# A Mamba scan on one core: one POOL product behind a later input product, one projection a state earlier, one product a place later

## The chip, the core and the metric

The kernel runs on one core of a Trainium2 chip. The metric is the device time of one execution in microseconds. TensorE is called PE, VectorE DVE, ScalarE ACT, GpSimd POOL and SyncE SP, as in the profile.

## What is computed

Layer 0 of the reference is a bidirectional Mamba block over 8 sequences of 768 tokens; layer 1 is attention and a mixture of experts. The change touches layer 0 alone, whose heart is this, for 512 channels and 16 states:

```python
dbl = xc @ xp
dt, Bm, Cm = (dbl[..., :DTR], dbl[..., DTR:DTR + DS], dbl[..., DTR + DS:])
delta = jax.nn.softplus(dt @ dw + db)
def step(h, t):
    d_t, B_t, C_t, x_t = t
    dA = jnp.exp(d_t[..., None] * A)
    h = dA * h + (d_t * x_t)[..., None] * B_t[:, None, :]
    y = jnp.einsum('bds,bs->bd', h, C_t)
```

It is done for two layers, two token orders (`blk`) and two directions, and a layer norm follows the sum of the two directions.

## The kernel before

**Chunks and rounds.** A sequence is cut into two chunks of 384 tokens, so a stage (a layer, an order, a direction) has 16 chunks, and there are 8 stages: 128 rounds, one chunk each. Stages alternate between forward and backward (`back`). A round of `cur` works off its 16 states `s` in turn. Beside that it prepares the next chunk `nxt` (its projections and `delta`), begins the one after (`nn`: its input projection and convolution) and closes the one before (`prv`: output projection and, where `prv` is of a backward stage, the layer norm). Each engine has its program written out by hand, in `round_`, and waits on counting semaphores; tables of numbers at the top of the file say in which state a piece stands. In this text (s, c) is channel block c (of 4) in state s, and "backward round" means one whose `prv` is of a backward stage: 62 of the 128 (15, and one more behind the second stage of a layer, twice each; the last chunk of a layer is closed by `end`). The other 66 are called forward rounds.

**A state.** POOL makes `dbx = du * B` (line 599; four buffers, so it may run ahead until the scan of state s - 4 is done). ACT makes `a_bank = exp(delta * A)` for each c (line 974; two banks, so `make_a` of one waits for the scan two before it). DVE scans `hs = a*hs + dbx` (line 1097), four a state; after the first scan of state s it multiplies state s - 1 by C (line 1043, `hc`), which PE has spread over the partitions into `c_bank` (line 631, `widen_c`). PE sums `hc` over the states in `y_bank` by products with the identity (line 645, `add_state`); the DVE product of state s needs the sum of state s - 2 to be done. For states 1 and 11 (`POOL_C`) POOL multiplies by C in place of DVE (`times_c`, line 540, C by a DMA into `c_wide`), and for state 1 it adds the skip term (`add_skip`, line 528); ACT may read the step projection of the next chunk only behind that (`skip_added`).

**Beside the states,** as the tables set it before. The low projection `xc @ xp` of `nxt` stands on PE in state 2 (`PE_LOW`, line 702, into the second prep bank). ACT takes it in state 3 (`ACT_LOW`, `keep_low`): line 869 to `low`, line 871 cast to `bc_parts`, then after c = 3 the first x projection of `nn` (lines 812 and 815). The step projections stand in states 3 and 4 (`PE_STEP`, line 712), each read twice by ACT (lines 860, 861). POOL makes `T1` (line 557, twice), `delta` (562) and `du = delta * xc` (567, `POOL_DU`, state 12) for `nxt`. In state 13 of a backward round POOL normalises (`close`, line 575, `POOL_NORM`), and ACT, behind its (13, 0), waits for that and applies weight and bias (line 951, twice, `ACT_AFFINE`) before it makes (13, 1). PE convolves block 3 in state 13 (line 689), on a bank that ACT seeds behind (13, 1) (line 842). In state 14 POOL subtracts the second rounded part from `low` (line 548) and ACT casts what is left (line 879).

In the round in which `nn` is the first chunk of a stage, POOL also makes the diagonals of the convolution's taps (`set_taps`, in state 3).

Of the kernel before, what the change touches and what calls it, by code (L numbers as in the profile page):

```python
# [34 lines left out]
NLOW = DT0 + DTR  # L35


PE_LOW = 2
PE_STEP = {3: (0, 1), 4: (2, 3)}
PE_OUT = {5: 0, 6: 1}  # L40
PE_VAR = 9
PE_C_FIRST = range(2, 10)
PE_X_FIRST = (1,)
PE_X = {1: (0,), 7: (1,), 8: (2,), 9: (3,)}
PE_CONV = {10: 0, 11: 1, 12: 2, 13: 3}
PE_Z = {14: (0, 1), 15: (2, 3)}

ACT_SILU, ACT_AHEAD = 1, 0
ACT_LOW, ACT_CAST = 3, (11, 14)
ACT_STEP = {4: (0, 1), 5: (2, 3)}  # L50
ACT_U, ACT_W, ACT_LN, ACT_V = 6, 7, 8, 9
ACT_OUT = {6: 0, 7: 1}
ACT_SQUARE, ACT_RSTD, ACT_AFFINE = 8, 10, 13
ACT_X_LATE = 3
ACT_X = {ACT_X_LATE: (0,), 9: (1, 2), 10: (3,)}
ACT_SEED = {10: 0, 11: 1, 12: 2, 13: 3}
ACT_CONV = {11: 0, 12: 1, 13: 2, 14: 3}
ACT_HALO = 14
ACT_SKIP = {14: (0, 1), 15: (2, 3)}

POOL_C = (1, 11)
POOL_SUB, POOL_T1 = (6, 14), (8, 10)
POOL_DELTA, POOL_DU = 11, 12
POOL_NORM, POOL_FINAL = 13, 15
POOL_TAPS, POOL_ROWS = 3, 11

# [100 lines left out]
def mamba(nc, X, ident, eps5, w):  # L167
    with ExitStack() as ctx:
# [331 lines left out]
        def _(pool):  # L500
# [23 lines left out]
            def add_skip(ch):  # L524
                k = POOL_C[0]
                pool.wait_ge(skip_made.sem, skip_made.at(ch.g, MC))
                pool.wait_ge(pool_cmul_done.sem, pool_cmul_done.at(ch.g, 1))
                nc.gpsimd.tensor_tensor(hc[:, k % 2], hc[:, k % 2], tmp[:, :, :], ALU.add).then_inc(skip_added.sem, 1)
# [7 lines left out]
            def times_c(ch, k):  # L536
                pool.wait_ge(c_loaded.sem, c_loaded.at(ch.g, 16 * pool_products(k + 1)))
                pool.wait_ge(scan_done.sem, scan_done.at(ch.g, MC * (k + 1)))
                pool.wait_ge(y_added.sem, y_added.at(ch.g, k - 1))
                nc.gpsimd.tensor_tensor(hc[:, k % 2], hs[:, k % 2, :, 1:], wide(c_wide[:, :]), ALU.mult  # L540
                                        ).then_inc(pool_cmul_done.sem, 1)
# [51 lines left out]
            def round_(cur, nxt, nn, prv):  # L593
                g = cur.g
                pool.wait_ge(du_ready.sem, du_ready.at(g, 1))
                for s in range(DS):
                    pool.wait_ge(b_loaded[s % SLOTS].sem, b_loaded[s % SLOTS].at(g, 16 * (s // SLOTS + 1)))
                    pool.wait_ge(scan_done.sem, scan_done.at(g, MC * (s - 3)))
                    nc.gpsimd.tensor_tensor(dbx_buffer(cur, s)[:, :, 1:], du[:, cur.half], wide(b_wide[:, s % SLOTS, :]), ALU.mult  # L599
                                            ).then_inc(dbx_ready.sem, 1)  # L600
                    if s - 2 in POOL_C:
                        times_c(cur, s - 2)
                    if s - 2 == POOL_C[0]:
                        add_skip(cur)
                    prepare(s, nxt)
                    if prv is not None:
                        close(s, prv)
                    if cur.first and s == POOL_ROWS:
                        centre_w_out(cur)
                    if nn.first and s == POOL_TAPS:  # L610
                        set_taps(nn)
# [8 lines left out]
        def _(pe):  # L620
# [4 lines left out]
            def widen_c(ch, s):  # L625
                if s == 0:
                    pe.wait_ge(split_step.sem, split_step.at(ch.g, 5))
                if s in POOL_C:
                    return
                pe.wait_ge(cmul_done.sem, cmul_done.at(ch.g, vector_products(s)))  # L630
                nc.tensor.matmul(c_bank[:, 0:HALF], pick[:, s:s + 1].broadcast_to([NLOW, P]), bc_parts[:, ch.half, :],  # L631
                                 start=True, stop=True).then_inc(c_ready.sem, 1)
# [135 lines left out]
            def round_(cur, nxt, nn, prv):  # L768
                for s in range(DS):
                    if s in PE_C_FIRST:  # L770
                        widen_c(cur, s)
                    if s in (POOL_C[0] + 1, POOL_C[0] + 2):
                        add_state(cur, s - 2)
                    beside(s, cur, nxt, nn, prv)
                    if s not in PE_C_FIRST:
                        widen_c(cur, s)
                    if s == 0 and prv is not None:
                        add_state(prv, DS - 1)
                    if s > POOL_C[0] + 1:
                        add_state(cur, s - 1)  # L780
# [9 lines left out]
        def _(act):  # L790
# [73 lines left out]
            def keep_low(ch):  # L864
                g, half = ch.g, ch.half
                act.wait_ge(low_made.sem, low_made.at(g, 1))
                act.wait_ge(split_step.sem, split_step.at(g, 0))
                act.wait_ge(b_stored.sem, b_stored.at(g, 0))
                nc.scalar.copy(low[:, :], LOWB[0:NLOW]).then_inc(low_kept.sem, 1)
                act.wait_ge(c_ready.sem, c_ready.at(g - 1, 0))  # L870
                nc.scalar.copy(bc_parts[:, half, :], LOWB[0:NLOW]).then_inc(split_step.sem, 1)

# [81 lines left out]
            def start(c0, c1):  # L954
                make_decay(c0)
                for s in range(DS):
                    take_x(s, c0)
                    seed(s, c0, None)
                for s in range(DS):
                    if s == ACT_SILU:  # L960
                        silu(c0, None)
                    take_x(s, c1)
                    seed(s, c1, None)
                    if s == ACT_LOW:
                        keep_low(c0)
                    prepare(s, c0)
                    prepare_later(s, c0)
                    if s == DS - 1:
                        for m in range(MC):
                            read_z(c0, m)  # L970
# [6 lines left out]
            def round_(cur, nxt, nn, prv):  # L977
                g = cur.g
                act.wait_ge(delta_ready.sem, delta_ready.at(g, 1))
                act.wait_ge(decay_step.sem, decay_step.at(cur.stage, 2))  # L980
                for s in range(DS):
                    for c in range(MC):
                        n = s * MC + c
                        if n not in AHEAD:
                            act.wait_ge(scan_done.sem, scan_done.at(g, n - 3 if n - 2 in AHEAD else n - 1))
                            make_a(cur, n).then_inc(a_ready.sem, 1)
                        if c == (3 if s == ACT_SILU else 0):
                            if s == 0 and prv is not None:
                                for m in (2, 3):
                                    read_z(cur, m)  # L990
                            if s == ACT_AHEAD:
                                act.wait_ge(z_read.sem, z_read.at(g, MC))
                                if prv is None:
                                    act.wait_ge(close_free.sem, close_free.at(g - 1, CLOSE))
                                for ahead in AHEAD:
                                    make_a(cur, ahead).then_inc(a_ahead.sem, 1)
                            if s == 0 and nxt.first:
                                make_decay(nxt)
                            if s == ACT_SILU:
                                silu(nxt, cur)  # L1000
                            if s != ACT_X_LATE:
                                take_x(s, nn)
                            if prv is not None:
                                normalise(s, prv)
                            prepare(s, nxt)
                            if s == DS - 1:
                                for m in (0, 1):
                                    read_z(nxt, m)
                        if c == 1:
                            if s == ACT_LOW:  # L1010
                                keep_low(nxt)
                            if prv is not None:
                                close(s, prv)
                            seed(s, nn, prv)
                            prepare_later(s, nxt)
                        if c == 3 and s == ACT_X_LATE:
                            take_x(s, nn)
                        if c == (3 if s == ACT_SILU else 2):
                            if s > 0:
                                save_carry(cur, s - 1)  # L1020
                            elif prv is not None:
                                save_carry(prv, DS - 1)
                        if c == (0 if s == ACT_SILU else 2):
                            put_carry(cur, s + 1) if s < DS - 1 else put_carry(nxt, 0)
# [713 lines left out]
```

## Time and profile before

| what | value |
|---|---|
| median of 3 runs | 12088.02 us (12086.94 to 12089.92) |
| the profiled execution | 12090.3 us |
| its span, first to last instruction | 12088.5 us |
| DVE busy | 10884.6 us (90%) |
| PE busy | 10981.4 us (91%) |
| ACT busy | 8712.2 us (72%) |
| POOL busy | 8968.5 us (74%) |
| mean granted clock of TensorE | 0.976 |

The span holds the loading of the tokens, the 128 rounds (up to some 10665 us), and then attention and experts. In the rounds nearly all scans and products of DVE follow each other without a pause, so a round is read by its few gaps on DVE: which instruction waited, how long, and what released it. "Busy" of PE is modelled. A timeline merges equal instructions that follow each other (x4 is four of them, and the duration is that of all four); the scans overlap their neighbours by some 0.08 us, so a product starts 0.08 us before the scan ahead of it is over.

### The profile page before, as it was taken

What the parts mean: (1) busy time and instruction counts of PE and PEld (TensorE: products, weight loads), DVE (VectorE), ACT (ScalarE), POOL (GpSimd) and SP (SyncE); (2) the same over time, 40 slices, a digit from 0 to 9 for tenths busy, and PEclk for the clock granted to TensorE, in tenths of its full rate; (3) what the DMA queues carried; (4) which work ended last, traced back from release to release, by engine and by line L of the source; (5) the groups of instructions that cost most, each with busy time, mean ns of one, the idle gap of its engine ahead of it and who ended that gap; (6) DMA issues with size and microseconds to landing.
All of it is one profiled execution on the core that took longest, in us unless ns stands there. A gap on an engine that the chain in (4) does not pass through costs nothing. (4 is left out here: it accounts for less than half of the span.)

```text
span 12088.5 us, 144834 instructions
## 1 busy us (share of the span) xinstructions
PE 10981.4 (91%) x30070; PEld 5426.6 (45%) x30070; DVE 10884.6 (90%) x11428; ACT 8712.2 (72%) x16649; POOL 8968.5 (74%) x3404
## 2 busy tenths in 40 slices
PE   7999999999999999989999999999999999977899
PEld 3444444444444444444444444444444444434577
DVE  6999999999999999989999999999999999955333
ACT  6777777877777778777777778777777778731232
POOL 5888888888888888878888888888888888820000
PEclk9999999999999999999999999999999999987999
DMA  2111111111111211111111111121111211110000
GB/s 63 49 51 47 53 57 53 52 56 56 51 50 48 60 51 54 55 50 55 49 51 48 57 56 54 52 60 50 51 50 48 62 52 54 53 32 0 4 9 10
DMA packets 446019, 578.53 MB, mean 48 GB/s; under 512 B 89504, under 2 KB 426320, under 8 KB 445152
## 3 DMA queue, kind: packets, MB, share of 16 engines
q1 hardware_dynamic: 445152, 569.40, 16.4%
q14 instruction: 620, 5.08, 0.1%
q8 instruction: 247, 4.05, 0.1%
HBM read 518.84 MB, written 50.38 MB: 47 GB/s over the span
## 5 line engine op out<-in xcount | busy, mean ns | idle before, releaser
L1097 DVE TENSOR_TENSOR_SCAN hs<-a_bank,dbx 128x384 f32<-128x384 f32 (+1 forms) x7936 | 6994.3, 938 | 301.6 <-ACT a_bank L974 200.0
L599 POOL TENSOR_TENSOR dbx<-du,b_wide 128x1536 f32<-128x1536 f32 x2048 | 5907.1, 2901 | 65.1 <-DVE hs L1097 48.4
L974 ACT ACTIVATE a_bank<-delta,decay 128x384 f32<-128x384 f32 x7936 | 4593.0, 581 | 1744.3 <-DVE hs L1097 1694.0
L645 PE MATMUL y_bank<-hc,ident 128*128 128x512 f32 x12288 | 5760.7, 605 | 0.0
L645 PEld LDWEIGHTS y_bank<-hc,ident 128*128 128x128 f32 x12288 | 2318.3, 193 | 2538.2 <-issue 2316.1
L1043 DVE TENSOR_TENSOR hc<-hs,c_bank 128x1536 f32<-128x1536 f32 x1792 | 3099.9, 1730 | 2.9 <-PE c_bank L631 1.6
L653 PE MATMUL prep_bank<-X,w_in 128*128 128x384 f32 x4144 | 1498.2, 495 | 196.8 <-DVE hs L1097 176.3
L540 POOL TENSOR_TENSOR hc<-hs,c_wide 128x1536 f32<-128x1536 f32 x256 | 743.8, 2905 | 1203.2 <-DVE hs L1097 1203.0
L689 PE MATMUL prep_bank<-xin,tap_diag 128*128 128x384 f32 x3120 | 1116.0, 493 | 62.7 <-ACT prep_bank L842 62.7
L631 PE MATMUL c_bank<-bc_parts,pick 112*128 112x384 bf16 x1792 | 595.8, 332 | 608.3 <-DVE hc L1043 598.5
L653 PEld LDWEIGHTS prep_bank<-X,w_in 128*128 128x128 f32 x4144 | 756.1, 191 | 821.8 <-DVE hs L1097 258.1
L557 POOL TENSOR_TENSOR tmp<-tmp,du 128x1536 f32<-128x1536 f32 x258 | 749.7, 2906 | 217.1 <-DVE hs L1097 112.7
L689 PEld LDWEIGHTS prep_bank<-xin,tap_diag 128*128 128x128 f32 x3120 | 567.5, 189 | 660.7 <-ACT prep_bank L842 247.6
L631 PEld LDWEIGHTS c_bank<-bc_parts,pick 112*128 112x128 bf16 x1792 | 174.0, 97 | 1270.8 <-DVE hc L1043 1135.0
L735 PE MATMUL prep_bank<-sz,w_out 128*128 128x384 f32 x2048 | 703.9, 486 | 4.0 <-issue 4.0
L1693 DVE SCALAR_TENSOR_TENSOR acc<-y_out,weight,acc 128x256 f32<-128x256 f32 x384 | 162.2, 478 | 460.7 <-PE y_out L1534 460.7
L1467 POOL TENSOR_TENSOR held<-X,n 128x768 f32<-128x768 f32 x16 | 29.3, 1831 | 704.1 <-DVE n L1618 704.1
L735 PEld LDWEIGHTS prep_bank<-sz,w_out 128*128 128x128 f32 x2048 | 382.3, 190 | 269.2 <-issue 51.1
L562 POOL TENSOR_TENSOR delta<-delta,tmp 128x1536 f32<-128x1536 f32 x129 | 374.7, 2905 | 95.8 <-ACT delta L900 95.7
L1461 POOL MEMSET moe_mean_w<- 128x128 f32 x1 | 0.2, 206 | 585.2 <-POOLq L1128 585.2
L1592 ACT ACTIVATE hg<-h_bank,b 128x384 f32<-128x384 f32 x256 | 134.9, 578 | 413.9 <-PE h_bank L1525 411.6
L712 PE MATMUL prep_bank<-low,w_step 16*128 16x384 f32 x1032 | 404.8, 511 | 2.2 <-issue 1.0
(165 smaller groups left out, 9956.2 us busy)
## 6 DMA issues: line engine op xcount, KB each, us to landing
b_wide<-bc_scratch SPq DMA_DIRECT2D x2052, 192.0 KB, 3.0
c_wide<-bc_scratch SPq DMA_DIRECT2D x256, 192.0 KB, 4.0
fwd_scratch<-fo SPq DMA_DIRECT2D x64, 384.0 KB, 2.6
fwd_in<-fwd_scratch SPq DMA_DIRECT2D x64, 384.0 KB, 3.5
res_scratch<-fo SPq DMA_DIRECT2D x32, 384.0 KB, 3.1
fwd_in<-res_scratch SPq DMA_DIRECT2D x32, 384.0 KB, 3.6
w_in<-in_L_conv_in_proj SPq DMA_DIRECT2D x9, 1024.0 KB, 5.5
bc_scratch<-low SPq DMA_DIRECT2D x129, 48.0 KB, 2.6
```

The source lines that it names most:

```text
L540: nc.gpsimd.tensor_tensor(hc[:, k % 2], hs[:, k % 2, :, 1:], wide(c_wide[:, :]), ALU.mult).then_inc(pool_cmul_done.sem, 1)
L557: nc.gpsimd.tensor_tensor(tmp[:, :, :], tmp[:, :, :], du[:, half], ALU.add).then_inc(relu_step.sem, 1)
L599: nc.gpsimd.tensor_tensor(dbx_buffer(cur, s)[:, :, 1:], du[:, cur.half], wide(b_wide[:, s % SLOTS, :]), ALU.mult).then_inc(dbx_ready.sem, 1)
L631: nc.tensor.matmul(c_bank[:, 0:HALF], pick[:, s:s + 1].broadcast_to([NLOW, P]), bc_parts[:, ch.half, :], start=True, stop=True).then_inc(c ...
L645: last = nc.tensor.matmul(y_bank[:, c:c + 512], ident[:, :], flat[:, c:c + 512], start=(s == 0), stop=(s == DS - 1))
L653: last = nc.tensor.matmul(to, w_in[:, ch.back, k, m * P:(m + 1) * P], rhs, start=(k == 0), stop=(k == KC - 1))
L689: last = nc.tensor.matmul(CONV[m], tap_diag[:, tap - 1, m, :], xin[:, m, tap:tap + HALF], start=False, stop=(tap == DCONV - 1), skip_group ...
L712: nc.tensor.matmul(STEP[m], w_step[:, m * P:(m + 1) * P], dt_low[:, :], start=True, stop=True).then_inc(step_made.sem, 1)
L735: last = nc.tensor.matmul(OUT[k], w_out[:, m, k * P:(k + 1) * P], turned(ch, sz[:, ch.half, m, :]), start=(m == 0), stop=(m == MC - 1))
L974: return nc.scalar.activation(decay_bank(n)[:, 1:1 + HALF], delta[:, ch.half, c, :], ACT.Exp, scale=decay[:, ch.back, c, s:s + 1])
L1043: nc.vector.tensor_tensor(hc[:, s % 2], hs[:, s % 2, :, 1:], wide(c_bank[:, 0:HALF]), ALU.mult).then_inc(cmul_done.sem, 1)
L1097: nc.vector.tensor_tensor_scan(hs[:, s % 2, c, first:], decay_bank(n)[:, first:1 + HALF], dbx_buffer(cur, s)[:, c, first:], 0.0, ALU.mult, ...
```

## The change

Six edits, in tables and in the places that read them.

- `PE_LOW` goes from 2 to 1: the low projection follows the x projection of state 1.
- In state 3, PE no longer spreads C first: 3 leaves `PE_C_FIRST`, so the step projections 0 and 1 stand ahead of C of state 3, and `add_state` of state 1 stands behind both.
- `ACT_LOW` goes from 3 to 2 and is split: `keep_low` (to `low`) behind (2, 1), `cast_low` (to `bc_parts`) behind (2, 3).
- The first x projection is taken by ACT behind (3, 0), and not behind (3, 3).
- `POOL_C_SLOT`: POOL's product of state 1, with the skip term, stands behind `dbx` of state 4, not of state 3. That of state 11 stays behind `dbx` of state 13.
- `POOL_DU` goes from 12 to 13, and as `prepare` stands behind `times_c` in a state's code, the product `du` now stands behind POOL's product of state 11.

```diff
-PE_LOW = 2
+PE_LOW = 1
-PE_C_FIRST = range(2, 10)
+PE_C_FIRST = (2, 4, 5, 6, 7, 8, 9)
...
-ACT_LOW, ACT_CAST = 3, (11, 14)
+ACT_LOW, ACT_CAST = 2, (11, 14)
...
-ACT_X_LATE = 3
-ACT_X = {ACT_X_LATE: (0,), 9: (1, 2), 10: (3,)}
+ACT_X = {3: (0,), 9: (1, 2), 10: (3,)}
...
 POOL_C = (1, 11)
+POOL_C_SLOT = {4: 1, 13: 11}
 POOL_SUB, POOL_T1 = (6, 14), (8, 10)
-POOL_DELTA, POOL_DU = 11, 12
+POOL_DELTA, POOL_DU = 11, 13
...
-                    if s - 2 in POOL_C:
-                        times_c(cur, s - 2)
-                    if s - 2 == POOL_C[0]:
-                        add_skip(cur)
+                    if s in POOL_C_SLOT:
+                        times_c(cur, POOL_C_SLOT[s])
+                        if POOL_C_SLOT[s] == POOL_C[0]:
+                            add_skip(cur)
                     prepare(s, nxt)
...
-                    if s in (POOL_C[0] + 1, POOL_C[0] + 2):
+                    if s == POOL_C[0] + 1:
                         add_state(cur, s - 2)
                     beside(s, cur, nxt, nn, prv)
                     if s not in PE_C_FIRST:
                         widen_c(cur, s)
+                    if s == POOL_C[0] + 2:
+                        add_state(cur, s - 2)
...
                 nc.scalar.copy(low[:, :], LOWB[0:NLOW]).then_inc(low_kept.sem, 1)
+
+            def cast_low(ch):
+                g, half = ch.g, ch.half
                 act.wait_ge(c_ready.sem, c_ready.at(g - 1, 0))
                 nc.scalar.copy(bc_parts[:, half, :], LOWB[0:NLOW]).then_inc(split_step.sem, 1)
...
-                            if s != ACT_X_LATE:
-                                take_x(s, nn)
+                            take_x(s, nn)
...
-                        if c == 3 and s == ACT_X_LATE:
-                            take_x(s, nn)
+                        if c == 3 and s == ACT_LOW:
+                            cast_low(nxt)
```

PE, states 1 to 3 of a round, before (prep_bank is written by the x, low and step projections, c_bank by `widen_c`, y_bank by `add_state`):

```order
L653 MATMUL prep_bank<-X,w_in 128x384 x2
L630 REGISTER_ALU
L631 MATMUL c_bank<-bc_parts,pick 128x384
L645 MATMUL y_bank<-hc,ident 128x512 x3
L696 REGISTER_ALU
L698 REGISTER_ALU
L702 MATMUL prep_bank<-xc,w_low 112x384 x4
L630 REGISTER_ALU
L631 MATMUL c_bank<-bc_parts,pick 128x384
L645 MATMUL y_bank<-hc,ident 128x512 x3
L708 ISA
L709 ISA
```

The same place of the changed kernel:

```order
L653 MATMUL prep_bank<-X,w_in 128x384 x2
L696 REGISTER_ALU
L698 REGISTER_ALU
L702 MATMUL prep_bank<-xc,w_low 112x384 x4
L630 REGISTER_ALU
L631 MATMUL c_bank<-bc_parts,pick 128x384
L645 MATMUL y_bank<-hc,ident 128x512 x3
L708 ISA
L709 ISA
L712 MATMUL prep_bank<-low,w_step 128x384 x2
L630 REGISTER_ALU
L631 MATMUL c_bank<-bc_parts,pick 128x384
```

The low projection (L702) moved ahead of C and the sum of state 0, and the step projections (L712) ahead of C of state 3; behind them the sums of states 1 and 2 follow each other.

POOL, state 13 of a backward round, before (dbx is the input of the scans, hc from c_wide the product of state 11, fo the layer norm):

```order
L599 TENSOR_TENSOR dbx<-du,b_wide 128x4x384
L567 TENSOR_TENSOR du<-delta,xc 128x1536
L598 REGISTER_ALU
L599 TENSOR_TENSOR dbx<-du,b_wide 128x4x384
L537 REGISTER_ALU
L539 REGISTER_ALU
L540 TENSOR_TENSOR hc<-hs,c_wide 128x1536
L573 ISA
L574 ISA
L575 TENSOR_TENSOR fo<-fo,fwd_in 128x768
L598 REGISTER_ALU
L599 TENSOR_TENSOR dbx<-du,b_wide 128x4x384
```

The same place of the changed kernel:

```order
L599 TENSOR_TENSOR dbx<-du,b_wide 128x4x384
L537 REGISTER_ALU
L539 REGISTER_ALU
L540 TENSOR_TENSOR hc<-hs,c_wide 128x1536
L567 TENSOR_TENSOR du<-delta,xc 128x1536
L573 ISA
L574 ISA
L575 TENSOR_TENSOR fo<-fo,fwd_in 128x768
L598 REGISTER_ALU
L599 TENSOR_TENSOR dbx<-du,b_wide 128x4x384
```

The product `du` (L567) moved from ahead of `dbx` of state 13 to behind the product of state 11 (L540), and so ahead of the norm (L575) and of `dbx` of state 14.

## Rows read from the trace of the kernel before

**Rows 1.** Windows, a forward and a backward round: time, busy by engine, PEclk, DMA.

```profile
620.20:701.01 80.81, 75.66 (x200) 35.49 (x199) 79.63 (x80) 63.48 (x125) 67.85 (x25) 0.98 0.17 50
1681.00:1763.66 82.66, 75.44 (x203) 35.71 (x202) 81.13 (x83) 66.06 (x127) 71.08 (x28) 1.00 0.18 54
```

**Rows 2.** Waits, whole span: us in total, times, longest us.

```profile
DVE hs L1097 <- ACT a_bank L974: 200.0, 204, 82.0
DVE hs L1097 <- POOL dbx L599: 68.9, 63, 15.5
```

**Rows 3.** Timeline of POOL, states 2 to 5 of the round from 1681.00: start, duration, idle before.

```profile
1693.25 2.90 POOL L540 TENSOR_TENSOR hc<-hs,c_wide 128x1536 f32<-128x1536 f32 x1 [7.22 <-DVE hs L1097]
...
1699.16 8.62 POOL L599 TENSOR_TENSOR dbx<-du,b_wide 128x1536 f32<-128x1536 f32 x3
```

**Rows 4.** Timeline of DVE, state 4 of that round, and state 3 of the next.

```profile
1702.18 0.96 DVE L1097 TENSOR_TENSOR_SCAN hs<-a_bank,dbx 128x385 f32<-128x385 f32 x1 [0.53 <-POOL dbx L599]
...
1706.04 2.66 DVE L1097 TENSOR_TENSOR_SCAN hs<-a_bank,dbx 128x385 f32<-128x385 f32 x3 [0.39 <-ACT a_bank L974]
...
1783.66 2.65 DVE L1097 TENSOR_TENSOR_SCAN hs<-a_bank,dbx 128x384 f32<-128x384 f32 x3 [0.99 <-ACT a_bank L974]
```

**Rows 5.** Timeline of ACT, states 1 and 3 of the round from 1763.66.

```profile
1770.92 1.49 ACT L799 ACTIVATE xc<-xc 128x1536 f32<-128x1536 f32 x1
...
1782.28 0.48 ACT L869 COPY low<-prep_bank 112x384 f32<-112x384 f32 x1 [2.35 <-PE prep_bank L702]
```

**Rows 6.** Timeline of PE, states 2 and 3 (both backward rounds), and one window's clock.

```profile
1699.32 2.78 PE L645 MATMUL y_bank<-hc,ident 128*128 128x512 f32 x6
...
1774.90 0.34 PE L631 MATMUL c_bank<-bc_parts,pick 112*128 112x384 bf16 x1 [2.60 <-DVE hc L1043]
1775.07 4.44 PE L645 MATMUL y_bank<-hc,ident 128*128 128x512 f32 x6
1779.32 2.78 PE L702 MATMUL prep_bank<-xc,w_low 128*112 128x384 f32 x8
...
1775.90:1779.30 3.40, 3.40 (x5) 1.29 (x4) 3.40 (x5) 2.30 (x5) 3.26 (x2) 0.51 0.03 5
```

**Rows 7.** POOL, state 13 of the round from 1681.00; `du`'s line (busy, mean ns, idle).

```profile
1744.45 2.90 POOL L540 TENSOR_TENSOR hc<-hs,c_wide 128x1536 f32<-128x1536 f32 x1 [1.33 <-DVE hs L1097]
1747.32 1.54 POOL L575 TENSOR_TENSOR fo<-fo,fwd_in 128x768 f32<-128x768 f32 x1
1748.82 2.90 POOL L599 TENSOR_TENSOR dbx<-du,b_wide 128x1536 f32<-128x1536 f32 x1
...
L567 POOL TENSOR_TENSOR du<-delta,xc 128x1536 f32<-128x1536 f32 x129 | 375.1, 2908 | 0.1
```

**Rows 8.** Timelines of ACT, DVE and PE there.

```profile
1748.89 1.30 ACT L951 ACTIVATE fo<-fo,ln_b,ln_w 128x384 f32<-128x384 f32 x2
1750.10 0.56 ACT L974 ACTIVATE a_bank<-delta,decay 128x384 f32<-128x384 f32 x1
...
1750.70 3.76 DVE L1097 TENSOR_TENSOR_SCAN hs<-a_bank,dbx 128x385 f32<-128x385 f32 x4 [0.32 <-ACT a_bank L974]
...
1751.32 2.20 PE L689 MATMUL prep_bank<-xin,tap_diag 128*128 128x384 f32 x6 [0.31 <-ACT prep_bank L842]
1753.36 0.33 PE L631 MATMUL c_bank<-bc_parts,pick 112*128 112x384 bf16 x1
```

**Rows 9.** Timelines of POOL, DVE and ACT, states 13 and 14 of the round from 620.20.

```profile
685.41 2.90 POOL L599 TENSOR_TENSOR dbx<-du,b_wide 128x1536 f32<-128x1536 f32 x1
688.27 0.91 POOL L548 TENSOR_TENSOR low<-low,bc_parts 64x384 f32<-64x384 f32 x1
...
688.34 3.49 DVE L1097 TENSOR_TENSOR_SCAN hs<-a_bank,dbx 128x384 f32<-128x384 f32 x4
...
691.28 0.51 ACT L879 CAST bc_parts<-low 32x384 bf16<-32x384 f32 x1
...
693.46 0.56 ACT L974 ACTIVATE a_bank<-delta,decay 128x384 f32<-128x384 f32 x1
```

More of the change, by code:

```diff
@@ L965, in start @@
                         keep_low(c0)
+                        cast_low(c0)
                     prepare(s, c0)
```

## The prediction

> **What bounds the kernel now.** I read the windows of single rounds first, then the waits, then the timelines around each wait. In a forward round DVE is busy 79.63 of 80.81 us, in a backward one 81.13 of 82.66 [rows 1]. PE, ACT and POOL each have pauses. So DVE sets the pace, a round can gain at most its 1.2 to 1.5 us of DVE gaps, and whatever holds DVE longer costs in full. The waits name the gaps: the scans waited 200.0 us for ACT's `a_bank` and 68.9 us for POOL's `dbx` [rows 2]. The longest of each (82.0 and 15.5) are the start, before anything can be scanned. The rest recurs in every round at the same places.
>
> **The gap in states 3 and 4.** It comes in two forms. In the round from 1681.00, POOL stood 7.22 us idle until it could multiply state 1 by C, then did that and the skip, and began `dbx` of state 4 only at 1699.16 [rows 3]. The first of the three there ends at 1702.06, and scan (4, 0) started at 1702.18, 0.53 late; (4, 2) lost another 0.39 to ACT [rows 4]. In the round from 1763.66, ACT stood 2.35 us before `low`, waiting for the low projection, and the `a_bank` of (3, 2) stood behind it: 0.99 us of DVE [rows 5, 4]. There PE's clock was at 0.51, that is at 1.2 in place of 2.4 GHz, from 1775.90 to 1779.30, after 2.60 us without a matmul, and the sum over the state took 4.44 us against 2.78 [rows 6].
>
> **What the change takes away there.** `dbx` of state 4 moves into POOL's 7.22 us of idleness, where 2.87 fit (spacing of POOL's products, 1744.45 to 1747.32 [rows 7]). The product of state 1 is released by the scan as before, so `dbx` of state 4 is there some 12 us early and that of state 5 comes where 4 was, 5 us before its scan. This also hides the stage-end rounds, where the taps' diagonals stood ahead of it. On PE, `xc` is ready at 1772.41 [rows 5], and the low projection (2.78) goes into the 2.60 us of idleness. C of state 2 shifts by 0.2 to 0.3 us and its reader is DVE's product some 5 us later, so that costs nothing. ACT takes `low` (0.48) where it would wait for DVE, casts behind (2, 3), takes x behind (3, 0), and no longer stands behind PE ahead of (3, 2). The step projections are through by the time C of state 3 is wanted, so ACT reads them a microsecond earlier and (4, 2) is on time. I give the change all of it: for ACT 200.0 - 82.0, less what belongs to state 13 of the 62 backward rounds (0.32 at (13, 1) [rows 8] and, read as 0.14, what the four scans behind it take over the 3.49 of other fours [rows 9]; 0.46 x 62 = 28.5), is **89.5**; for POOL 68.9 - 15.5 is **53.4**. Gain: **142.9 us**, 1.1 a round. Its bounds are 0 and this; below 0 is rival 3.
>
> **What the change adds: `du` behind the product of state 11.** Before, `du` ran while nothing waited for POOL: after it POOL still stood 1.33 us until the scan of state 11 was done [rows 7]. That scan, not POOL, sets when the product of state 11 starts, so what moves from ahead of it to behind it is not repaid: POOL idles 4.2 us ahead, and all that follows is 2.87 us later. I take the spacing; the duration is 2.908 [rows 7]. The page "Perfetto Trace Analysis" of the Trainium skill, section "GPSIMD Instruction", also says to trust the spacing of POOL's instructions over the reported span; by the span the term below would be 62 x 0.04 = 2.4 us larger.
>
> *Backward rounds.* Next on POOL is the norm, 1747.32, now 1750.19. Its reader on ACT is line 951, started at 1748.89, 0.03 after the norm's end; behind it stands the `a_bank` of (13, 1) at 1750.10, and DVE's scan (13, 1) was already 0.32 late for it [rows 8]. There is no slack anywhere in this chain, so ACT and DVE are held 2.87 us. `dbx` of state 14 is later by the same, is ready at 1754.6, and its scan (1750.70 + 3.76 - 0.93 = 1753.53 before) would by then stand at 1756.4: not held a second time. After this PE, ACT, POOL and DVE are all shifted alike. Cost: 62 x 2.87 = **177.9 us**.
>
> *Forward rounds.* There is no norm; next is `dbx` of state 14, 685.41 before, now 688.28 and done at 691.18 [rows 9]. Its scan started at 688.34 + 3.49 - 0.93 = 690.90 and can now start 0.12 behind it (as in rows 3 and 4), at 691.30: 0.40 late. POOL's subtraction (0.91) then ends at 692.05, ACT's cast goes from 691.28 to 692.09, and with it the `a_bank` of (14, 2) from 693.46 to 694.27, ready at 694.83. That scan stood at 694.26 and is now wanted at 694.66: another 0.19. Cost: 66 x 0.59 = **38.9 us**. Its bounds are 0.40 and 2.87 a round.
>
> *The clock.* In backward rounds PE has nothing between the sum over states, which ended 0.31 before 1751.32, and the convolution that ACT seeds behind (13, 1) [rows 8]: 0.31 + 2.87 = 3.2 us idle. The nearest row is the 2.60 us that preceded the fall to 0.51 [rows 6]; the mean clocks of three rounds (0.98 and 1.00 [rows 1], and the one with the fall) say that it follows in about half of them. If it falls, the convolution (2.0 us of work) takes up to 2.0 more, 1.4 on average over where the stretch begins, and C of state 13 behind it ends at 1753.69 with DVE's product due at 1750.70 + 3.76 - 0.08 = 1754.38: 0.7 of slack. So 0.7 in half to two thirds of 62 rounds: **24 us**, with 0 and 62 x 1.3 = 80 as bounds. The Trainium skill's page "TensorE: Matmul & The Clock Gate", section "What's actually happening", has the slow level as the default, released by activity: by it this new idleness loses a clock that the filled one of states 1 and 2 gives back. The trace agrees for the old idleness; none here shows the new one.
>
> **The sum.** 142.9 - 177.9 - 38.9 - 24 = -98 us. On the profiled execution's 12090.3 that is 12188, on the median of the runs, 2.3 lower, **12186 us**: slower by 0.8%. A difference under 0.2% (24 us) can't be told from none here. The other edits (the prologue, one per kernel) are within 1 us: nothing is scanned there.
>
> **Rivals.**
> 1. *Faster: ACT's wait for the norm isn't what holds (13, 1).* If ACT could make (13, 1) in spite of the norm, the only thing late in a backward round is `dbx` of state 14, ready at 1754.59 + 0.12 against 1753.53: 1.18 x 62 = 73. Then 12088 - 143 + 73 + 39 = 12057 us; it decides for faster as soon as the hold in state 13 is under 1.3 us. Against it: in the code the wait stands ahead of (13, 1), and it was met with 0.03 to spare [rows 8]. Chance 0.07.
> 2. *No difference.* Part of the 2.87 is absorbed by something that I count as rigid (ACT's following waits in state 13 to 15), to about 1.6 a backward round: 12088 + 99 + 39 - 143 = 12083. Chance 0.06.
> 3. *Much slower: a new wait takes the place of the gap in state 3.* The sum of state 1 now ends at 1702.10 [rows 6] and DVE's product of state 3 wants it; without the 0.53 of rows 4 that product is due at 1702.43, with 0.3 us to spare. At half clock the sum takes 1.66 more [rows 6] and holds DVE 1.3, all that was gained: 12186 + 143 = 12329. Against it: it needs a fall there, and the idleness that preceded it is filled. Chance 0.05.
> 4. *The change doesn't do what it says at `dbx` of state 4,* because B isn't there so early: POOL's 53 us stay, 12239. Chance 0.04.
>
> **How the numbers follow.** The forecast has the remaining 0.78. The range takes the clock's lower bound (12162) and half of the forward and backward terms' uncertainty below that, to 12125; above, the clock in all rounds (12242), cut to 12235, which reaches rival 4. Rivals 1 to 3 stay outside. Faster by over 0.2%: 0.07; within: 0.06; slower: 0.87.
>
> **What would show it.** Right: no wait of DVE left in states 3 and 4, POOL's idleness ahead of state 1's product down from 7.2 to about 4.3, ahead of state 11's up from 1.33 to 4.2; in backward rounds a wait of some 3.2 us at scan (13, 1) for ACT, round 84.4 us or more; in forward rounds 0.40 at (14, 0) for POOL and 0.2 at (14, 2), round 80.3; rounds in which the clock falls in state 13. Wrong: a backward round under 83 us, or any new gap in state 4.

## The result

The changed kernel takes **12480.46 us** (median of 4, 12479.57 to 12481.0), the one before in the same comparison 12088.97: a ratio of 1.0324, with an interval of 1.0306 to 1.0341. The forecast was 12186, slower by 0.8%; it is slower by 3.2%. The direction holds, the size doesn't, and the time lies far outside the range, 12125 to 12235.

The windows of a forward and of a backward round after the change (time, busy by engine, PEclk, DMA), where [rows 1] had 80.81 and 82.66:

```profile
625.69:707.41 81.72, 76.12 (x200) 35.39 (x199) 79.70 (x81) 63.42 (x125) 67.83 (x26) 0.98 0.16 49
2145.04:2233.74 88.70, 80.05 (x204) 37.64 (x203) 81.31 (x83) 66.06 (x128) 71.16 (x27) 0.94 0.17 50
```

The work of DVE is the same (79.70 and 81.31); its gaps are not. The forecast had 80.3 and 84.4. PE's clock in the backward round is 0.94, where it was 1.00. The waits of DVE and of ACT's `fo` (us in total, times, longest), in place of [rows 2]:

```profile
DVE hs L1102 <- ACT a_bank L980: 298.3, 136, 83.7
...
ACT fo L956 <- POOL fo L575: 188.1, 64, 3.5
...
DVE hc L1048 <- PE y_bank L645: 168.5, 120, 2.4
...
DVE hc L1048 <- PE c_bank L631: 124.8, 114, 1.6
...
DVE hs L1102 <- POOL dbx L599: 41.1, 67, 15.5
```

The first and the last are close to what was foreseen. Of ACT's row 83.7 us are the start and 195.8 stand at (13, 1), 3.16 in each of 62 backward rounds; the other 19 are short waits, 11.1 of them at (14, 2) of backward rounds. POOL's row less its 15.5 has 25.6 us, 0.4 in each forward round. What wasn't foreseen stands between: DVE's *products* wait, 168.5 us for the sum in `y_bank`, at the product of state 3 in 120 of 128 rounds, and 124.8 us for C, at the products of states 13 (89.5 us, in all 62 backward rounds) and 14 (33.3 us, in 50).

**State 13 of the backward round from 2145.04**, timelines of POOL, ACT, DVE and PE (start, duration, idle before), which answer to [rows 7, 8]:

```profile
2208.90 2.90 POOL L540 TENSOR_TENSOR hc<-hs,c_wide 128x1536 f32<-128x1536 f32 x1 [4.18 <-DVE hs L1102]
2211.77 2.90 POOL L567 TENSOR_TENSOR du<-delta,xc 128x1536 f32<-128x1536 f32 x1
2214.63 1.54 POOL L575 TENSOR_TENSOR fo<-fo,fwd_in 128x768 f32<-128x768 f32 x1
```

```profile
2216.21 1.31 ACT L956 ACTIVATE fo<-fo,ln_b,ln_w 128x384 f32<-128x384 f32 x2 [2.95 <-POOL fo L575]
2217.42 0.56 ACT L980 ACTIVATE a_bank<-delta,decay 128x384 f32<-128x384 f32 x1
...
2222.88 0.48 ACT L829 COPY xc<-prep_bank 128x384 f32<-128x384 f32 x1 [2.05 <-PE prep_bank L689]
```

```profile
2218.02 3.76 DVE L1102 TENSOR_TENSOR_SCAN hs<-a_bank,dbx 128x384 f32<-128x384 f32 x4 [3.16 <-ACT a_bank L980]
2223.36 1.75 DVE L1048 TENSOR_TENSOR hc<-hs,c_bank 128x1536 f32<-128x1536 f32 x1 [1.58 <-PE c_bank L631]
...
2229.50 1.75 DVE L1048 TENSOR_TENSOR hc<-hs,c_bank 128x1536 f32<-128x1536 f32 x1 [0.69 <-PE c_bank L631]
```

```profile
2218.64 4.21 PE L689 MATMUL prep_bank<-xin,tap_diag 128*128 128x384 f32 x6 [3.15 <-ACT prep_bank L844]
2222.64 0.52 PE L631 MATMUL c_bank<-bc_parts,pick 112*128 112x384 bf16 x1
2222.96 3.60 PE L645 MATMUL y_bank<-hc,ident 128*128 128x512 f32 x6
```

POOL is idle for 4.18 us ahead of the product of state 11 (1.33 before), and the norm stands behind `du`; ACT waits 2.95 for it, DVE 3.16 at (13, 1). That is the forecast to 0.1 us. A second delay follows from it: PE, idle for 3.15 us, convolves in 4.21 us where it took 2.20 [rows 8], and C behind it (0.52 against 0.33) holds DVE's products of states 13 and 14 for 1.58 and 0.69.

**States 2 to 4 of the same round**, timelines of PE and DVE, which answer to [rows 4, 6], and the clock of two stretches of it (the second lies in state 13 and 14):

```profile
2156.98 2.74 PE L645 MATMUL y_bank<-hc,ident 128*128 128x512 f32 x6
2161.27 1.55 PE L712 MATMUL prep_bank<-low,w_step 16*128 16x384 f32 x4 [1.55 <-ACT xin L817]
2163.46 0.51 PE L631 MATMUL c_bank<-bc_parts,pick 112*128 112x384 bf16 x1 [0.64 <-DVE hc L1048]
2163.75 6.76 PE L645 MATMUL y_bank<-hc,ident 128*128 128x512 f32 x12
```

```profile
2168.05 1.75 DVE L1048 TENSOR_TENSOR hc<-hs,c_bank 128x1536 f32<-128x1536 f32 x1 [1.24 <-PE y_bank L645]
```

```profile
2163.30:2166.60 3.30, 3.14 (x5) 1.60 (x6) 3.30 (x5) 2.03 (x4) 3.30 (x3) 0.50 0.00 0
2217.90:2224.60 6.70, 5.96 (x9) 2.96 (x10) 4.85 (x5) 4.15 (x11) 6.70 (x5) 0.50 0.18 45
```

No scan waits in states 3 and 4 any more. But PE waits 1.55 us for ACT's x ahead of the step projections and 0.64 for the product of state 2 ahead of C, the clock falls to 1.2 GHz, and the sums of states 1 and 2 take 6.76 us (twelve rows of 128x512; six took 2.74 a state earlier). The product of state 3, which needs the first of them, is 1.24 late: more than the 0.92 to 0.99 that was there before [rows 4].

### The profile page after: what moved, and what is told of

It is laid out like the page before. It is cut to its first block and busy times, and to the rows that moved or that the text cites. A ratio compares the mean times of both kernels' runs of the same rounds, so it can differ in the third digit from the quotient of the medians.

```text
span 12479.2 us, 144834 instructions
## 1 busy us (share of the span) xinstructions
PE 11268.8 (90%) x30070; PEld 5524.2 (44%) x30070; DVE 10904.8 (87%) x11428; ACT 8695.7 (70%) x16649; POOL 8975.8 (72%) x3404
## 5 line engine op out<-in xcount | busy, mean ns | idle before, releaser
L645 PE MATMUL y_bank<-hc,ident 128*128 128x512 f32 x12288 | 5849.0, 615 | 0.0
L645 PEld LDWEIGHTS y_bank<-hc,ident 128*128 128x128 f32 x12288 | 2394.2, 198 | 2659.2 <-issue 2438.9
L1048 DVE TENSOR_TENSOR hc<-hs,c_bank 128x1536 f32<-128x1536 f32 x1792 | 3105.8, 1733 | 303.5 <-PE y_bank L645 168.5
L540 POOL TENSOR_TENSOR hc<-hs,c_wide 128x1536 f32<-128x1536 f32 x256 | 743.7, 2905 | 993.7 <-DVE hs L1102 993.7
L689 PE MATMUL prep_bank<-xin,tap_diag 128*128 128x384 f32 x3120 | 1233.8, 535 | 239.7 <-ACT prep_bank L844 239.7
L689 PEld LDWEIGHTS prep_bank<-xin,tap_diag 128*128 128x128 f32 x3120 | 612.3, 204 | 877.9 <-ACT prep_bank L844 425.3
L712 PE MATMUL prep_bank<-low,w_step 16*128 16x384 f32 x1032 | 406.6, 513 | 192.9 <-ACT xin L817 192.7
```

Of the source, the lines that this page charges most:

```text
L645: last = nc.tensor.matmul(y_bank[:, c:c + 512], ident[:, :], flat[:, c:c + 512], start=(s == 0), stop=(s == DS - 1))
L689: last = nc.tensor.matmul(CONV[m], tap_diag[:, tap - 1, m, :], xin[:, m, tap:tap + HALF], start=False, stop=(tap == DCONV - 1), skip_group ...
L712: nc.tensor.matmul(STEP[m], w_step[:, m * P:(m + 1) * P], dt_low[:, :], start=True, stop=True).then_inc(step_made.sem, 1)
L1048: nc.vector.tensor_tensor(hc[:, s % 2], hs[:, s % 2, :, 1:], wide(c_bank[:, 0:HALF]), ALU.mult).then_inc(cmul_done.sem, 1)
```

## The experiments

The kernel before ran beside each and took 12089.1 to 12090.2 us. A title gives the run's short name, by which the text refers to it. "C" is the theory that the clock does it, "O" that PE's order does. "By the spacing" means the distance of each DVE instruction to the one before it, by its place in the round, summed over all rounds but the first.

**e1. The product `du` put back.**

```diff
-POOL_DELTA, POOL_DU = 11, 13
+POOL_DELTA, POOL_DU = 11, 12
```

> The changed kernel with the product du back in state 12 (POOL_DU = 12), all else as changed. Theory H (the hold): du behind POOL's product of state 11 makes the norm and dbx of state 14 2.87 us later, ACT waits for the norm ahead of (13, 1), and PE's idleness there lowers its clock. Then the waits of DVE in states 13 to 15 go: 177 us at (13, 1), 125 us for C of states 13 and 14, 39 us in forward rounds; 12480 - 341 = about 12140 us, with the waits for the sum in y_bank in state 4 (168 us) left. Rival: most of the loss comes from state 3 and what follows from it in the same round; then du back gives less than 240 us, over 12240.

12109.02 us; ratio 1.0016 (1.0006 to 1.0026). What `du`'s move brought to states 13 to 15 is gone, 371 us in all, 30 more than expected; at (13, 1) the 18.6 us are left that stood there before the change. These are DVE's waits:

```profile
DVE hc L1048 <- PE y_bank L645: 173.3, 104, 2.4
...
DVE hs L1102 <- ACT a_bank L980: 111.6, 72, 83.9
```

So the moves in states 1 to 4 by themselves gain nothing: a wait of 173 us took the place of the ones removed.

**e2. The product `du` moved alone,** in the kernel before.

```diff
-POOL_DELTA, POOL_DU = 11, 12
+POOL_DELTA, POOL_DU = 11, 13
```

> The kernel before with POOL_DU = 13 alone. Theory H: the hold (178 us), the forward rounds' dbx of state 14 (39 us) and the waits for C behind a convolution at half clock (125 us) appear without any of the other edits: about 12430 us. Rival: the clock falls in state 13 only because the stalls of state 3 put every round at the same place of the clock's stretches; without them it falls in about half of the rounds and costs 24 us, as predicted: about 12330 us.

12403.78 us; ratio 1.0256 (1.0239 to 1.0273). The waits at (13, 1) are there in full, and the time lies between the two expectations, as does what C costs DVE (70 us, against 125 and 24). The waits:

```profile
DVE hs L1097 <- ACT a_bank L974: 388.8, 258, 82.9
...
DVE hs L1097 <- POOL dbx L599: 91.9, 127, 15.4
...
DVE hc L1043 <- PE c_bank L631: 70.4, 93, 1.6
```

Neither holds as it stood: the fall in state 13 needs nothing of the rest, and is dearer than I had it, but the whole change makes it dearer still. This edit (+314) and the rest without it (+19) add up to 333 of the 391 us. The traces show where the other 58 are: from e2 to the changed kernel the spacing ahead of DVE's products of states 13, 14 and 15 grows by 61 us in the backward rounds. In both kernels the clock falls there in most of them (55 and 61 of 62), but it stays down for 4.1 us on average in e2 and for 6.0 in the changed kernel, and so C of state 13 is late in 56 rounds there and in 62 here, by 0.82 and 1.44 us. Why it stays down longer with the rest of the change in place isn't shown.

**e3. The product of state 1 moved alone,** in the kernel before.

```diff
+POOL_C_SLOT = {4: 1, 13: 11}
...
-                    if s - 2 in POOL_C:
-                        times_c(cur, s - 2)
-                    if s - 2 == POOL_C[0]:
-                        add_skip(cur)
+                    if s in POOL_C_SLOT:
+                        times_c(cur, POOL_C_SLOT[s])
+                        if POOL_C_SLOT[s] == POOL_C[0]:
+                            add_skip(cur)
```

> The kernel before with POOL's product of state 1 behind dbx of state 4 alone. Expected: the 53 us that DVE waited for dbx at (4, 0) go, 12036 us. Rival: ACT's a_bank of (4, 0) or (4, 2) is late next, and 20 us or less are gained, over 12065.

12071.57 us; ratio 0.9983 (0.9974 to 0.9993). The rival holds: of the 53 us 18 come back. POOL's row is gone from the waits but for the start, and ACT's has grown from 200.0 [rows 2], by waits at (4, 1), 23.0 us in 59 rounds, and more at (4, 2):

```profile
DVE hs L1098 <- ACT a_bank L975: 226.0, 260, 79.2
```

**e4. PE kept at work in state 3,** on top of the kernel with `du` back. A tile of zeros is multiplied with the identity and added into `y_bank`, which changes no value: seven times ahead of the step projections, three times behind.

```diff
+            def fill(count):
+                for _ in range(count):
+                    nc.tensor.matmul(y_bank[:, 0:P], ident[:, :], zeros[:, :], start=False, stop=False,
+                                     skip_group_check=True)
...
                     if s == POOL_C[0] + 1:
                         add_state(cur, s - 2)
+                    if s == 3:
+                        fill(7)
                     beside(s, cur, nxt, nn, prv)
+                    if s == 3:
+                        fill(3)
```

> As e1 (du in state 12), with PE kept at work in state 3: seven products of the identity with a tile of zeros, added into y_bank, ahead of the step projections and three behind them (about 0.2 us each, where PE waited 1.55 us for ACT's x and 0.64 us for the product of state 2). Theory C (clock): the sum of state 1 is late only because the clock falls in that idleness; the 168 us of waits for y_bank at DVE's product of state 3 go: about 11970 us, and PE's clock shows no fall near 18 us of a round. Theory O (order): the sum is late because it stands behind the step projections and C; then the waits stay, 12140 us or a little more.

**11920.55 us**; ratio 0.986 (0.9844 to 0.9877). It has more work than e1, in the same order, and is 188 us faster. The windows of a forward and a backward round and PE's timeline in states 2 to 4 of the second:

```profile
612.29:691.94 79.65, 76.51 (x220) 37.33 (x219) 79.46 (x81) 63.43 (x125) 67.88 (x25) 1.00 0.17 51
2062.04:2143.52 81.48, 77.74 (x223) 38.10 (x222) 80.79 (x82) 66.08 (x128) 71.08 (x28) 1.00 0.18 55
```

```profile
2076.33 1.73 PE L661 MATMUL y_bank<-zeros,ident 128*128 128x128 f32 x14
2078.05 1.55 PE L719 MATMUL prep_bank<-low,w_step 16*128 16x384 f32 x4
2079.53 0.94 PE L661 MATMUL y_bank<-zeros,ident 128*128 128x128 f32 x6
2080.30 0.33 PE L633 MATMUL c_bank<-bc_parts,pick 112*128 112x384 bf16 x1
2080.47 5.31 PE L647 MATMUL y_bank<-hc,ident 128*128 128x512 f32 x12
```

The clock stays at 1.00, the same twelve matmuls take 5.31 in place of 6.76, and no product of DVE waits for PE: the forward round has 0.19 us of DVE's idleness left. In e1 the clock falls in 103 rounds between 16 and 20 us behind the round's first scan; here in none. Theory C is shown, and O refuted with it: the sum stands where it stood.

**e9. Only the first seven.**

```diff
-                    if s == 3:
-                        fill(3)
```

> As e4, but with the seven products ahead of the step projections alone, and the 0.64 us ahead of C of state 3 left idle. If the 1.55 us wait for ACT's x is what costs the clock, the time stays at e4's 11920 us (within 10); if both pieces count, falls near 18 us of a round come back in part and the time lies between 11940 and 12109.

11994.74 us; ratio 0.9921 (0.9905 to 0.9938). Both pieces count. The 0.6 us ahead of C of state 3 are idle again in nearly every round; in 49 of them the clock falls behind it, and in 49 DVE waits:

```profile
DVE hc L1057 <- PE y_bank L647: 67.2, 49, 1.4
```

**e7. C of state 3 and the sum ahead of the step projections again,** with `du` back and no zeros.

```diff
-PE_C_FIRST = (2, 4, 5, 6, 7, 8, 9)
+PE_C_FIRST = range(2, 10)
...
-                    if s == POOL_C[0] + 1:
+                    if s in (POOL_C[0] + 1, POOL_C[0] + 2):
                         add_state(cur, s - 2)
...
-                    if s == POOL_C[0] + 2:
-                        add_state(cur, s - 2)
```

> As e1 (du in state 12), but in state 3 PE spreads C of state 3 and adds state 1 ahead of the step projections, as before the change. PE then waits 3.4 us between the sum of state 0 and C of state 3. Theory C (clock): the idleness is longer and in one piece, the clock falls at least as often, and the sum of state 1, which now starts at the same time, is as late: within 30 us of e1's 12109, or slower. Theory O (order): the sum is no longer behind the step projections, and the waits of DVE for y_bank in state 4 (173 us in e1) go: under 12000 us.

12337.78 us; ratio 1.0209 (1.0192 to 1.0226): slower than e1 by 229 us, the far side of what theory C allows. PE's timeline in the same states, then DVE's:

```profile
2150.74 0.34 PE L631 MATMUL c_bank<-bc_parts,pick 112*128 112x384 bf16 x1 [3.73 <-DVE hc L1046]
2150.91 4.44 PE L645 MATMUL y_bank<-hc,ident 128*128 128x512 f32 x6
2155.28 1.55 PE L712 MATMUL prep_bank<-low,w_step 16*128 16x384 f32 x4
```

```profile
2155.45 1.75 DVE L1046 TENSOR_TENSOR hc<-hs,c_bank 128x1536 f32<-128x1536 f32 x1 [1.36 <-PE y_bank L645]
2157.84 0.96 DVE L1100 TENSOR_TENSOR_SCAN hs<-a_bank,dbx 128x384 f32<-128x384 f32 x1 [0.63 <-ACT a_bank L978]
2159.29 0.96 DVE L1100 TENSOR_TENSOR_SCAN hs<-a_bank,dbx 128x384 f32<-128x384 f32 x1 [0.49 <-ACT a_bank L978]
```

The idleness is in one piece, 3.73 us, and the sum as slow, so theory O fails here too. But the sum has only a small part in the 229 us: by the spacing of DVE's instructions against e1, 48 us are at the product of state 3 and 169 at (4, 1) and (4, 2). There the step projections stand behind C and the slow sum, and ACT, which reads them, is late.

**e5. The changed kernel with PE at work in both places,** `du` in state 13. The zeros of e4, and 14 more ahead of the convolution:

```diff
+                    if s == 13 and prv is not None and prv.back:
+                        fill(14)
```

> The changed kernel (du in state 13) with the products of zeros of e4 in state 3, and 14 more ahead of the convolution of state 13 in backward rounds, where PE waited 3.15 us for ACT's seed. Theory: the hold and the clock are two costs. The clock's two parts go (168 us for y_bank in state 4, 125 us for C in states 14 and 15, and the overlap lost at each such wait), the hold stays: 3.2 us of waiting at (13, 1), backward rounds of about 84.4 us, forward ones of 80.3; e4 plus 62 x 2.87 plus 66 x 0.59 = 11920 + 217 = about 12140 us. Rival: C of state 13 is late because all of PE's queue is held, whatever the clock; then only some 170 us go, 12270 us or more.

12135.61 us; ratio 1.0038 (1.0024 to 1.0052). The waits for C and for `y_bank` are gone, the hold stays:

```profile
DVE hs L1115 <- ACT a_bank L993: 284.7, 76, 80.5
...
DVE hs L1115 <- POOL dbx L601: 40.7, 67, 15.6
```

```profile
616.37:696.62 80.25, 76.71 (x220) 37.31 (x219) 79.60 (x81) 63.44 (x125) 67.81 (x26) 1.00 0.18 50
2092.04:2176.39 84.35, 80.88 (x251) 41.38 (x250) 80.80 (x82) 66.10 (x128) 71.08 (x28) 1.00 0.18 53
```

The rounds are 80.25 and 84.35 us. Against e4 the move of `du` costs 215.1 us; the terms were 177.9 + 38.9 = 216.8. By the spacing of DVE's instructions 176.9 of it are at (13, 1) and 38 in state 14 of forward rounds: 0.46 a round at (14, 0), where 0.40 was foreseen, and 0.08 at (14, 2), where it was 0.19. And the clock alone is 12480.5 - 12135.6 = **345 us** of the changed kernel.

**e8. The norm ahead of `du`,** still both in state 13, with the zeros of state 3.

```diff
-                    prepare(s, nxt)
+                    if s != POOL_NORM:
+                        prepare(s, nxt)
                     if prv is not None:
                         close(s, prv)
+                    if s == POOL_NORM:
+                        prepare(s, nxt)
```

> The changed kernel with the products of zeros in state 3, and in state 13 POOL's norm ahead of du, not behind it. Theory H: ACT's wait for the norm was what held (13, 1); that wait goes. What is left of du's move is dbx of state 14: 1.18 us late in 62 backward rounds (73 us) and 0.59 in 66 forward ones (39 us): e4 + 112 = about 12030 us, and PE's clock doesn't fall in state 13. Rival: (13, 1) is held by something else that du delays; then 3 us of waiting stay there, 12200 us or more.

12032.31 us; ratio 0.9953 (0.9936 to 0.9969), as expected: e4 + 111.8. The wait for the norm was what held (13, 1). `dbx` of state 14 is next, 1.18 us in 62 rounds and 0.4 in 66:

```profile
DVE hs L1116 <- POOL dbx L601: 113.9, 129, 15.7
...
DVE hs L1116 <- ACT a_bank L994: 110.2, 71, 85.6
```

**e10. Was the clock also the price of the gap before the change?** Twelve products of the identity with itself, into the second prep bank, in the 2.60 us ahead of C of state 2 [rows 6] of the kernel before.

```diff
+                    if s == 2:
+                        fill(cur, 12)
                     if s in PE_C_FIRST:
                         widen_c(cur, s)
```

> The kernel before with twelve products of the identity with itself into the second prep bank (overwritten later) in the 2.60 us that PE waited ahead of C of state 2. Theory: the clock no longer falls there, so every round takes the form of the one from 1681.00, which loses 0.53 us to dbx and 0.39 to a_bank in state 4 in place of 0.99 at (3, 2); the time hardly moves, 12075 to 12095 us. Rival: the clock alone made the low projection late and the wait was its price; then 60 us or more go, under 12030.

12085.83 us; ratio 0.9996 (0.9986 to 1.0006). No difference in time, and yet the wait at (3, 2) was the clock's: of its 70 us in 70 rounds 2 are left, though the low projection stands where it did. Every round then takes the other form instead, in which `dbx` and (4, 2) are late:

```profile
DVE hs L1105 <- POOL dbx L599: 111.9, 127, 15.4
```

**e11.** With the product of state 1 moved as well:

```diff
+POOL_C_SLOT = {4: 1, 13: 11}
...
+                    if s in POOL_C_SLOT:
+                        times_c(cur, POOL_C_SLOT[s])
...
```

> e10 with POOL's product of state 1 behind dbx of state 4. Theory: without the moves of the low projection and of x on ACT, ACT's step projections come too late in state 4 and (4, 1) and (4, 2) wait some 0.6 us in every round in place of dbx: about 12045 us, so the gain of e4 needs the projection moved as well. Rival: with the clock kept and dbx early nothing is left to wait for in states 3 and 4: about 11950 us.

12060.46 us; ratio 0.9977 (0.9968 to 0.9987), 15 us over the theory's figure and far from the rival's. ACT is next, at (4, 1) and (4, 2) of nearly every round. In the second row, from a backward round, it waits in state 4 for the step projections, which in state 3 stand on PE behind C and the sum; the granted clock of that round is 1.00:

```profile
DVE hs L1106 <- ACT a_bank L983: 218.8, 325, 80.5
...
2109.91 0.58 ACT L869 ACTIVATE delta<-prep_bank,step_bias 128x384 f32<-128x384 f32 x1 [1.43 <-PE prep_bank L719]
```

So three things were late for the same microsecond, each hidden by the one before: the low projection behind a slow clock, POOL's `dbx`, and the step projections behind C and the sum on PE. The products in state 2 and the move at `dbx` take away the first two and gain 30 us; e4, in which the third is gone as well, gains 169. Its step over e11, 140 us, comes at full clock from the moves of the low projection, of ACT's reads and of PE's order in state 3 together; which of them it needs was not taken apart.

## Why the prediction was right and wrong

- *The gain in states 3 and 4* was 142.9 us, with the low projection filling PE's idleness. The gaps that it lists went, every one. e4 gains 169.5 on the kernel before, 27 more than the waits' sum. The spacing of DVE's instructions shows most of that: at (3, 2), (4, 0) and (4, 2) it shrinks by 162 us in all, where the waits listed sum to 143 in some 190 places. That is 0.1 us more at each, about the 0.08 by which its instructions overlap when nothing is waited for. So the sum of the waits is not the bound that I took it for.
- *The hold in backward rounds and `dbx` in forward ones,* 216.8 us: 215.1 between e4 and e5. The chain (product of state 11, `du`, norm, `fo`, (13, 1)) and its 3.16 us are as worked out. In the forward term 0.40 + 0.19 came as 0.46 + 0.08 (and 0.05 spread over the rest of the state), so that its total is right in part by two errors that cancel. Rival 1's 73 + 39 us are what e8 measured, 111.8, once the norm is moved.
- *The step that failed* is in the part on what the change takes away in state 3: "The step projections are through by the time C of state 3 is wanted". They were, by 0.64 us; but the idleness between and ahead of them was priced at nothing. I saw that ACT would take x early, and that the sum of state 1 would be due with 0.3 us to spare, but not that PE, whose old idleness of 2.60 was filled, would have a new one of 1.55 + 0.64 just ahead of that sum. The clock fell in state 2 in 70 rounds before; after the change it falls in state 3 in 119. Rival 3 had this mechanism, at 1.3 us a round and 143 in all, and got a chance of 0.05, on the ground that "the idleness that preceded it is filled". It was moved, not filled. It cost 168.5 us of waits, and 181 from e5 to the changed kernel by the spacing of DVE's instructions in state 4 (188 between e4 and e1).
- *The term that was mis-sized* is the clock in state 13: 24 us, bounds 0 and 80. By the same spacing it cost 165, in states 14 and 15 and the start of the next round; the two parts make up the 345 us that the zeros take out. I had the fall in half to two thirds of the rounds and only one thing behind it, C of state 13. It came in 61 of 62, covered the whole convolution and the sum behind it (2217.90 to 2224.60 at 0.50), and so C of state 14 was late too. The bound of 80 was for the product of state 13, and that one alone waited 89.5 us.
- The pieces are -169.5 + 215.1 + 345 = +391 us. Each is the difference between one run and the next, so they must add up; what bears them out is that the spacing of DVE's instructions puts the same amounts at the places named.

The page "TensorE: Matmul & The Clock Gate" of the Trainium skill, section "What's actually happening", was used for state 13 and for the idleness that the low projection fills, and not for what opened in state 3. By its rule, that the slow clock is where the engine returns to without activity, every place where a change leaves PE waiting has to be priced. The traces agree: 0.50 after the waits of 1.55 and 0.64 us, 1.00 where zeros filled them.

## What to carry to other kernels

When an edit fills an idle stretch of TensorE, look where the idleness went: write out when each matmul group's inputs arrive in the new order, and price every wait that is left as if the matmuls behind it ran at half clock, with all that read them; that is an upper bound, as here the clock did not fall behind every one. When a step moves across an instruction whose start another engine sets, the idle time ahead of that instruction can't repay it: the whole duration lands on what is behind, here on the norm and, through it, on every engine. And where several things are late for one microsecond, each alone is worth next to nothing, so price them together, but test them apart.

## What the hardware showed that was not expected

Short waits of TensorE cost it the clock: in e9, with 0.61 to 0.64 us idle between busy stretches in nearly every round, it fell behind them in 49 of 128 rounds; with 1.55 + 0.64 us, in the changed kernel, in 119. Matmuls of zeros with the identity, 0.12 us each by spacing (14 in 1.73 us), kept it at 1.00, and the kernel with 20 such rows more a round was the fastest of all: 11920.55 us, 1.4% under the kernel before. And the fall was far from evenly spread: in the changed kernel it came in nearly every round at the same two places, some 18 us behind the round's first scan and, in backward rounds, some 73; in the kernel before it came some 11.5 us behind it, in 70 rounds, and not in the others.
